# One of sixteen states without transposes, softplus with a second VectorE instruction, and the routed bias on VectorE

### What is the reference?

```python
# x: (4, 2048, 256)
x = x + layernorm(mamba(layernorm(x)))
x = x + layernorm(routed_ffn(layernorm(x)))

def mamba(x):            # d_inner 512, 16 states
    xr, z = split(x @ in_proj_w.T)
    xc = silu(causal_conv4(xr) + conv_b)
    dt_in, Bm, Cm = split(xc @ x_proj_w.T, [16, 32])
    dt = softplus(dt_in @ dt_proj_w.T + dt_proj_b)
    dA = exp(dt[..., None] * A)                      # A = -exp(A_log)
    dBx = dt[..., None] * Bm[:, :, None, :] * xc[..., None]
    h_t = dA_t * h_{t-1} + dBx_t                     # over the 2048 tokens
    y = (h_t * C_t).sum(states) + xc * D
    return layernorm((y * silu(z)) @ out_proj_w.T + x)

def routed_ffn(x):       # each position goes to one of 8 experts
    return x @ W[idx].T + b[idx]
```

### Which lines change?

State 7 of each chunk (`DIRECT`) leaves the common path. GpSimd multiplies u of all four blocks, channels on the partitions, by the row of B that is broadcast from DRAM, and writes the product into a `v` buffer. ScalarE writes that state's decays into the two `bx` banks, and the scan reads decays from PSUM and products from SBUF. Rows of B are stored with those of C and take their turn in the same ring of four row buffers. Of the softplus, max(x, 0) + ln(1 + exp(-|x|)), the exponent is now made by a second VectorE instruction, and ScalarE takes one exponential per block in place of an Abs per block and an exponential over all four. In the routed layer the bias matmul is gone; VectorE adds a bias row, loaded onto all partitions, while it moves the product out of PSUM, and the layer norm that follows reads SBUF. The tables that place the pieces, and the order of a tile's scatters and row copy, are changed too.

```diff
+DIRECT = (7,)
-    bc = nc.dram_tensor("c_scratch", [2, NS, T], F32, kind="Internal").ap()
+    bc = nc.dram_tensor("c_scratch", [2, 2 * NS, T], F32, kind="Internal").ap()
...
+            def times_b(j):
+
+                i = ROW_AT["B", j]
+                pool.wait_ge(u_done, ND * (j // G + 1))
+                if direct(j - NV):
+                    pool.wait_ge(scan_done, ND * (j - NV + 1))
+                else:
+                    pool.wait_ge(bx_done, ND * (j - NV + 1 - n_direct(j - NV + 1)))
+                pool.wait_ge(c_loaded[i % NCC], 16 * (i // NCC + 1))
+                nc.gpsimd.tensor_tensor(by_unit(v[j % NV]), u[:, :, :],
+                                        cc[:, i % NCC:i % NCC + 1, :].broadcast_to([P, ND, T]), ALU.mult).then_inc(bp_done, 1)
             def beside(c, g):
 
+                if g + 2 in DIRECT:
+                    times_b(G * c + g + 2)
...
                 elif what == "D":
-                    wait(act, filled["U"], NT * k)
-                    act.wait_ge(d_relu, count(job, k))
-                    nc.scalar.activation(spt[:, d, :], src[:], ACT.Abs, bias=dtb[:, d:d + 1]).then_inc(d_abs, 1)
+
+                    act.wait_ge(d_neg, count(job, k))
+                    nc.scalar.activation(spt[:, d, :], spt[:, d, :], ACT.Exp, bias=dtb[:, d:d + 1]).then_inc(sp_exp, 1)
...
-            def softplus_exp(k):
-                act.wait_ge(d_abs, ND * (k + 1))
-                nc.scalar.activation(spt[:], spt[:], ACT.Exp, scale=-1.0).then_inc(sp_exp, 1)
-
...
-                wait(act, scan_done, unit - NDA + 1)
-                nc.scalar.activation(dA[:, unit % NDA, :], dt[c % 2][:, d, :], ACT.Exp,
+                if direct(unit // ND):
+                    act.wait_ge(scan_done, unit - 1)
+                    nc.scalar.activation(bx[unit % 2][:], dt[c % 2][:, d, :], ACT.Exp,
+                                         scale=neg_a[:, d, g:g + 1]).then_inc(dp_done, 1)
+                    return
...
-                    if unit + LEAD < UNITS * NCH:
+                    if direct(unit // ND):
+                        decay(unit)
+                    if unit + LEAD < UNITS * NCH and not direct((unit + LEAD) // ND):
                         decay(unit + LEAD)
                     j = G * c + n // ND + 1
-                    if j < G * NCH:
+                    if j < G * NCH and not direct(j):
                         scale_u(j, n % ND)
...
-                    turn_v(c, n)
+                    if not direct(n // ND):
+                        turn_v(c, n)
...
-                    nc.tensor.matmul(both, ones_row, b_ffn[:, bass.ds(e, 1), :].broadcast_to([1, 2, DM]), start=True,
-                                     stop=False)
...
+                    wait(dve, filled["U"], NT * k)
+                    wait(dve, bp_done, n_direct(G * k))
+                    dve.wait_ge(d_relu, count(job, k))
+                    nc.vector.scalar_tensor_tensor(spt[:, d, :], dt[k % 2][:, d, :], -2.0, src[:], ALU.mult,
+                                                   ALU.add).then_inc(d_neg, 1)
...
-                nc.vector.tensor_tensor_scan(hb[:, g % HB, n % ND, :], dA[:, unit % NDA, :], bx[unit % 2][:],
+                if direct(unit // ND):
+                    dve.wait_ge(dp_done, ND * n_direct(unit // ND) + n % ND + 1)
+                    dve.wait_ge(bp_done, n_direct(unit // ND) + 1)
+                    decays, product = bx[unit % 2][:], by_unit(v[unit // ND % NV])[:, n % ND, :]
+                else:
+                    dve.wait_ge(da_done, n_ringed(unit) + 1)
+                    dve.wait_ge(bx_done, n_ringed(unit) + 1)
+                    decays, product = dA[:, n_ringed(unit) % NDA, :], bx[unit % 2][:]
+                nc.vector.tensor_tensor_scan(hb[:, g % HB, n % ND, :], decays, product,
...
+            def o_bias(k, turn_of, i, pair, e):
+
+                dve.wait_ge(g_mult, 2 * k + pair + 1)
+                wait(dve, scattered[(i - 3) % GB], 16 * BATCH * (turn_of + (i >= 3)))
+                nc.vector.tensor_tensor(by_batch(go[i % 3])[:, 2 * pair:2 * pair + 2, :],
+                                        po[i % 2][pair][:, :].rearrange("p (b o) -> p b o", b=2),
+                                        b_ffn[:, bass.ds(e, 1), :].broadcast_to([P, 2, DM]), ALU.add).then_inc(biased, 1)
+
             def o_stat(k, i, b):
                 wait(dve, o_aggr, BATCH * k)
-                dve.wait_ge(g_mult, 2 * k + b // 2 + 1)
-                nc.vector.bn_stats(o_stat_sb[:, b, :],
-                                   po[i % 2][b // 2][:, DM * (b % 2):DM * (b % 2 + 1)]).then_inc(o_stats, 1)
+                dve.wait_ge(biased, 2 * k + b // 2 + 1)
+                nc.vector.bn_stats(o_stat_sb[:, b, :], go[i % 3][:, DM * b:DM * (b + 1)]).then_inc(o_stats, 1)
```

More of the change, by code:

```diff
@@ L63 @@
 SUM_LATE = {
-    14: (0, 1), 15: (2,), 16: (3, 4, 5), 17: (6, 7, 8), 18: (9,), 20: (10,), 23: (11,), 25: (12, 13, 14),
-    28: (15, 16, 17)}
+    14: (0, 1), 15: (2, 3), 17: (4, 5, 6, 7), 18: (8, 9, 10), 20: (11,), 24: (12, 13, 14), 26: (15,), 27: (16,),
+    30: (17, 18), 31: (19, 20), 32: (21,), 33: (22,)}
 LAG = 11
 DVE_OUT = {
[5 rows of a table removed]
[5 rows of a table added]
 Y_OUT = {
-    10: (0,), 11: (1, 2), 13: (3,)}
+    10: (0,), 11: (1, 2), 12: (3,)}
 ACT_OUT = {
[3 rows of a table removed]
[3 rows of a table added]
 STATS = {
-    32: [(2, 1)], 34: [(2, 3)], 36: [(2, 0), (2, 2)], 39: [(1, 1), (1, 3)], 40: [(1, 2)], 43: [(1, 0)], 44: [(0, 0)],
-    47: [(0, 1), (0, 3), (0, 2)]}
+    3: [(2, 3)], 19: [(2, 1)], 30: [(2, 2)], 31: [(2, 0)], 34: [(1, 3), (1, 0)], 36: [(0, 1)], 37: [(1, 1)],
+    40: [(0, 2), (1, 2)], 41: [(0, 0)], 45: [(0, 3)]}
 APPLY = {
[L86 to L92, removed]
+    5: [(0, 0)], 16: [(0, 1)], 18: [(0, 2)], 19: [(0, 3)], 55: [(2, 2)], 58: [(2, 1)], 61: [(2, 0)], 62: [(2, 3)]}
+POOL_AT = {"x1_0": 0, "x1_1": 4, "halo": 4, "log_0": 8, "log_1": 8, "u_0": 9, "u_1": 11, "root": 12, "scale": 12,
+           "weight": 13, "bias": 15}
+AGGR_AT, SP_LOG = 47, 31
 PARAMS = [("eye", P), ("conv_w", ND * KC), ("conv_b", ND), ("dt_b", ND), ("A_log", ND * NS), ("D", ND)]
@@ L129, with rows_read, direct, n_direct @@
 LAST_IN = [[(job, k) for job, k in jobs_in_order() if bank_of(job, k) == i][-1] for i in range(NTURN)]
+def rows_read():
+    found = []
+    for c in range(NCH):
+        for g in range(G):
+            if G * c + g:
+                found.append(("C", G * c + g - 1))
+            if g + 2 in DIRECT:
+                found.append(("B", G * c + g + 2))
+    return found + [("C", G * NCH - 1)]
+ROWS = rows_read()
+ROW_AT = {row: i for i, row in enumerate(ROWS)}
+def direct(j):
+    return j % G in DIRECT
+def n_direct(j):
+    return sum(direct(i) for i in range(max(j, 0)))
+def n_ringed(unit):
+    return max(unit, 0) - ND * n_direct(max(unit, 0) // ND) - (max(unit, 0) % ND if direct(max(unit, 0) // ND) else 0)
+RINGED = [unit for unit in range(UNITS * NCH) if not direct(unit // ND)]
 def parts(tile, names):
@@ L251, in sandwich @@
         eps = cb_half[:, 1:2]
+        by_unit = lambda t: t[:, :, :].rearrange("p a b -> p (a b)").rearrange("p (d t) -> p d t", d=ND)
         flat = lambda t: t[:, :, :].rearrange("p a b -> p (a b)")
@@ L295, in sandwich @@
         t_out, x_out, c_read, xc_done = [sem(n) for n in ("t_out", "x_out", "c_read", "xc_done")]
-        xp_out, bt_out, d_relu, d_abs = [sem(n) for n in ("xp_out", "bt_out", "d_relu", "d_abs")]
+        xp_out, bt_out, d_relu, d_neg = [sem(n) for n in ("xp_out", "bt_out", "d_relu", "d_neg")]
         gated, o_out, z_tanh, z_done, u_out = [sem(n) for n in ("gated", "o_out", "z_tanh", "z_done", "u_out")]
@@ L305, in sandwich @@
         bx_done = sem("bx_done")
+        bp_done = sem("bp_done")
+        dp_done = sem("dp_done")
         state_saved = sem("state_saved")
@@ L328, in sandwich @@
         wf_loaded = sem("wf_loaded")
-        ones_set = sem("ones_set")
+        bf_loaded = sem("bf_loaded")
         row_set = sem("row_set")
@@ L345, in sandwich @@
         g_mult = sem("g_mult")
+        biased = sem("biased")
         o_stats = sem("o_stats")
@@ L432, in store_c, with load_row @@
                 sp.wait_ge(xp_out, k + 1)
-                sp.dma_start(bc[k % 2], dbl[R + NS:R + 2 * NS, :]).then_inc(bc_stored, 16)
-            def load_c(j):
-                wait(sp, hc_done, j - NCC + 1)
+                sp.dma_start(bc[k % 2], dbl[R:R + 2 * NS, :]).then_inc(bc_stored, 16)
+            def load_row(i):
+                what, j = ROWS[i]
+                if i >= NCC:
+                    read, of = ROWS[i - NCC]
+                    if read == "C":
+                        sp.wait_ge(hc_done, of + 1)
+                    else:
+                        sp.wait_ge(bp_done, n_direct(of) + 1)
                 sp.wait_ge(bc_stored, 16 * (j // G + 1))
-                src = bc[j // G % 2, j % G:j % G + 1, :].broadcast_to([P, T])
-                sp.dma_start(cc[:, j % NCC], src).then_inc(c_loaded[j % NCC], 16)
```

(60 more changed lines are left out.)

38 lines of the change are left out of this document (18 added, 20 removed), and 37 rows, old and new, of tables (ACT_OUT, DVE_OUT, PIECES).

### What did one profiled run look like?

How to read it: one execution, slowest core, us unless ns; L and a number is a source line. 1 busy time by engine, 2 the same in 40 slices (tenths; PEclk the granted TensorE clock), 3 DMA queues, 4 the chain that set the end, 5 groups by cost and what they waited for, 6 DMA issues and landing times. The chain is left out here.

```text
span 2002.7 us, 33722 instructions
## 1 busy us (share of the span) xinstructions
PE 1892.9 (95%) x11880; PEld 1443.3 (72%) x11881; DVE 1751.0 (87%) x2521; ACT 1761.5 (88%) x2880; POOL 1678.4 (84%) x945
## 2 busy tenths in 40 slices
PE   7889999999999999999999999999999998958996
PEld 4567778787777777777778787777777777745654
DVE  5888999999989999999999999989899998866675
ACT  2998999999999999999999999999999998846665
POOL 0598797989898998989898989898998989773766
PEclk9999999999999999999999999999999999988999
DMA  2111111121112111021212111211121110322231
GB/s 75 58 49 43 49 39 42 48 68 45 65 48 67 47 59 57 30 86 33 80 38 75 38 65 43 70 48 65 48 65 37 40 62 32 127 69 68 96 103 50
DMA packets 75844, 116.52 MB, mean 58 GB/s; under 512 B 12901, under 2 KB 38001, under 8 KB 75393
## 3 DMA queue, kind: packets, MB, share of 16 engines
q1 hardware_dynamic: 67442, 97.61, 15.6%
q0 software_dynamic: 8240, 16.81, 2.6%
HBM read 100.72 MB, written 20.99 MB: 61 GB/s over the span
## 5 line engine op out<-in xcount | busy, mean ns | idle before, releaser
L573 POOL TENSOR_TENSOR hb<-hb,cc 128x2048 f32<-128x2048 f32 x255 | 1161.1, 4556 | 57.6 <-DVE hb L1184 37.0
L1184 DVE TENSOR_TENSOR_SCAN hb<-dA,state,bx 128x512 f32<-128x512 f32 x768 | 946.8, 1265 | 68.4 <-PE bx L958 66.5
L734 ACT ACTIVATE dA<-dt,neg_a 128x512 f32<-128x512 f32 x1024 | 732.3, 715 | 40.7 <-DVE hb L1184 37.7
L746 ACT ACTIVATE v<-uT,bT 128x512 f32<-128x512 f32 x1020 | 726.5, 712 | 0.0
L958 PEld LDWEIGHTS bx<-params,v 128*128 128x128 f32 x4096 | 479.7, 141 | 291.3 <-issue 152.9
L958 PE MATMUL bx<-params,v 128*128 128x128 f32 x4096 | 622.1, 276 | 37.5 <-ACT v L746 20.2
L974 PE MATMUL y<-params,hb 128*128 128x128 f32 x4080 | 591.6, 274 | 7.7 <-POOL hb L573 7.6
L974 PEld LDWEIGHTS y<-params,hb 128*128 128x128 f32 x4080 | 475.6, 142 | 10.4 <-POOL hb L573 9.7
L1184 DVE TENSOR_TENSOR_SCAN hb<-dA,bx 128x512 f32<-128x512 f32 x256 | 301.2, 1207 | 39.0 <-PE bx L958 38.3
L907 PE MATMUL turn<-xr,conv_diag 128*128 128x512 f32 x384 | 187.0, 598 | 3.7 <-DVE xc L1139 3.7
L656 POOL DMA_INDIRECT out<-dt,row x92 | 92.4, 1005 | 59.9 <-DVE dt L1413 34.7
(11 more groups left out here) (171 smaller groups left out, 2118.5 us busy)
## 6 DMA issues: line engine op xcount, KB each, us to landing
cc<-c_scratch SPq DMA_DIRECT2D x256, 256.0 KB, 3.2
xf<-in_x SPq DMA_DIRECT2D x17, 512.0 KB, 3.6
xb<-in_x SPq DMA_DIRECT2D x15, 512.0 KB, 4.8
x_rows<-ob SPq DMA_DIRECT2D x15, 512.0 KB, 3.2
xc<-in_ffn_w SPq DMA_DIRECT2D x1, 2048.0 KB
out<-dt,row POOLq DMA_INDIRECT x92, 2.4
w_in<-in_in_w SPq DMA_DIRECT2D x1, 1024.0 KB, 6.9
w_out<-in_out_w SPq DMA_DIRECT2D x1, 512.0 KB, 5.6
```

The lines of the kernel that those rows point to most:

```text
L573: nc.gpsimd.tensor_tensor(hb[:, g % HB], hb[:, g % HB], cc[:, j % NCC:j % NCC + 1, :].broadcast_to([P, ND, T]), ALU.mult).then_inc(hc_done, 1)
L734: nc.scalar.activation(dA[:, unit % NDA, :], dt[c % 2][:, d, :], ACT.Exp, scale=neg_a[:, d, g:g + 1]).then_inc(da_done, 1)
L746: nc.scalar.activation(v[j % NV][:, m, :], uT[:, m, :], ACT.Copy, scale=bT[k % 2][:, m, s:s + 1]).then_inc(v_done, 1)
L1184: nc.vector.tensor_tensor_scan(hb[:, g % HB, n % ND, :], dA[:, unit % NDA, :], bx[unit % 2][:], state[:, n:n + 1] if c % PER else 0.0, ALU ...
```

### How long did it take before?

| | |
|---|---|
| time, median of 3 runs | 2007.0 us |
| profiled execution | 2004.51 us, span 2002.7 us |
| TensorE busy (weight loads apart) | 1892.9 us, 95% |
| ScalarE busy | 1761.5 us, 88% |
| VectorE busy | 1751.0 us, 87% |
| GpSimd busy | 1678.4 us, 84% |
| TensorE weight loads, beside the matmuls | 1443.3 us, 72% |

### Did it help?

The kernel now needs 5.6% more time.

The changed kernel takes 2120.05 us (median of 4 runs, 2115.63 to 2121.12); the kernel before took 2006.86 us beside it. The ratio is 1.0559, with a 95% interval of 1.054 to 1.0577: 113 us slower, where 28 us faster was forecast. Its profiled execution took 2120.78 us, its span is 2118.6 us.

A forecast was written before the change was run, and what follows sets the result against it. The prediction took TensorE to bound the steady chunks and, after the change, VectorE the routed end; 2007 us less 25 in the chunks and 3 in the end gave 1979 us, 8 times in 10 between 1962 and 1998.

The forecast's parts named there:

- TensorE is the limit, so its 2.4 us come off the chunk: Steady chunks: without state 7's 16 transposes a chunk falls from 109 to about 106.7 us, at most 38 us in all.
- the waits that were to shrink by half: Steady chunks: VectorE's 60.7 us on transposes, GpSimd's 92.8 on scans; halving gives 38 us, two thirds of that counted: 25.
- VectorE's 2.7 us fit into its idle time: Steady chunks: four added VectorE instructions of about 0.67 us bring it to 104.5 us, still under TensorE's 106.
- its rival: Steady chunks: VectorE keeps its idle time, so 2.7 us join every chunk: about 2050 us; chance of any slowdown 0.09.
- The stated way to the other side: Steady chunks: each scan still waits for its neighbours, adding 43 us, about 2050 us; chance of any slowdown 0.09.
- forecast 3 us less: Routed end: VectorE's two 0.67 us additions a tile replace TensorE's bias products; 3 us saved in all.
- sparing TensorE 2.2 us a tile: Routed end: bias products cost TensorE, busy 100.33 of 110 us, 46 us over the window, 2.2 us a tile.
- That VectorE would limit the end was forecast: Routed end: two 0.67 us additions join VectorE's about 5.5 us a tile, making it the limit, GpSimd's scatters close behind.
- the chunk was taken as 109 us: Steady chunks: rows that run once per chunk count 11 in 1200 us, so about 109 us each, TensorE busy 108.
- A routed tile was taken as 7.2 us: Routed end: a tile lasts 7.2 us or so, of which VectorE works about 5.5 us.

### Why was the prediction wrong?

**The main cause.** A chunk is 16 states of four scans each. Both new operations act in states 5 to 8, where VectorE (in states 5 and 6) had no idle time and ScalarE little (in the chunk looked at 1.2 us of 7.1 in state 5, less in the others), and they make exactly these states longer; at the places of the kernel before, the transposes that TensorE is spared give nothing back. A chunk's step, from its first scan to that of the next, was 106.7 us. With the bias on VectorE and the other pieces left at those old places it becomes 110.4 with the new softplus alone (+3.7), 110.9 with the direct state alone (+4.2) and 115.1 with both (+8.4); the changed kernel's new places win back 1.6, which leaves 113.5. That holds with both operations only: with one of them alone the new places are slower than the old (117.2 us for 110.4 with the softplus, 114.4 for 110.9 with the direct state), and the new places with neither were not run. The step, 6.8 us longer in the middle chunks and 97 us over all sixteen, is most of the 116 us by which the span grew. Another 13 us come from the routed end, and 5 us, not looked into, from the start.

**"TensorE is the limit, so its 2.4 us come off the chunk": failed.** It was read from a window of 350 us in which TensorE was busy 346.66. The transposes left as expected, 256 of them, but all from state 7, and the waits that were to shrink by half grew: in 1200 us VectorE's on the transposes from 60.7 to 73.3 us, GpSimd's on the scans from 92.8 to 109.1. What set state 7 with the direct state alone was ScalarE. In the common path it writes decays four units ahead and `v` one state ahead. For the direct state it can write a decay only when one of two PSUM banks is free, two scans earlier, and the program puts the decay at its own unit; so most of that work falls into the state itself. With the direct state alone and GpSimd's product made one slot earlier, ScalarE stood 35.6 us in 1200, 22 times, until a scan freed such a bank. In the chunk looked at its busy time in states 5 to 7 went from 5.94, 5.81 and 6.01 us to 2.60, 2.82 and 9.52, and state 7 from about 6 to 9.67 us, while its total work fell. In the changed kernel, in a chunk whose clock stayed at 1.00, ScalarE is busy 8.61 of state 7's 8.67 us. Two other explanations were tried and fell: taking away ScalarE's wait for GpSimd's product, 69.4 us in 1200, changed the step by 0.4 us, and moving the Abs instructions ahead of the decays left ScalarE busy 9.78 of 9.78 us in that state and no chunk's step shorter. More banks, or decays written earlier, were not tried, so which of the two holds ScalarE back is not shown.

The Trainium skill, in Perfetto Trace Analysis, section Identifying the Most-Contended Engine, says that the engine with the highest occupancy is the one to look for, but that matmul busy share is a poor measure of TensorE's distance from its peak; its section Optimization Strategy adds that kernels sometimes have regimes in which the most-contended engine changes. The rows bear out the last two: TensorE is recorded as busy for all of state 7 in the changed kernel, both where the state takes 8.67 us with the clock at 1.00 and where it takes 11.30 us with the clock partly at half, and the regimes here are single states.

**"VectorE's 2.7 us fit into its idle time": failed, and its rival was right for this part.** The size was right, 2.8 us per chunk (102.1 against 99.3 busy). The place was not looked at. VectorE's 7 us of idle time in a chunk lie in other states, 2.3 us of them in state 9; in states 5 and 6, where the softplus is, it was busy 7.13 of 7.13 and 5.81 of 5.81 us. With the new softplus alone these two states grew by 1.6 and 1.5 us, two new instructions of 0.69 us each. The stated way to the other side, VectorE keeping its idle time, named this with 43 us; with the new softplus and the routed bias alone the scans together took 52 us longer, the kernel 2075.2 us, and VectorE's idle time per chunk did not shrink (7.4 us before, 8.3 then).

**What the prediction did not see.** The softplus exponents are written over u. GpSimd's product reads u for the direct state, so the two parts of the change stand in each other's way: with both at the old places, taking GpSimd's product one slot earlier won 2.5 us a chunk (2151.6 to 2112.9 us). The new places avoid the wait by putting the softplus into state 6 and the output pieces into state 7. There ScalarE stood up to 9.1 us before the exponentials, state 8's transposes queued behind six pieces, and VectorE waited 1.73 us for them where the clock stayed at 1.00 and 4.1 to 5.7 where it fell. With the old softplus at the new places the kernel took 2125.3 us and without the direct state 2169.5: at those places undoing one part gives nothing back. How much the queue of pieces costs by itself is open, because the run that spread them made a new wait for a load.

The fall of TensorE's clock was not foreseen either. In the changed kernel the steps of the two chunks without a fall are 111.6 and 110.4 us, 4.8 and 3.6 more than the same chunks took before; those of the nine with one are 112.7 to 115.1. So about 3 us of such a step go with the fall, an estimate from chunks 3 to 13, and the rest of the loss is there without it.

**The routed end: forecast 3 us less, measured 13 us more.** A tile took 7.60 us before (its 23 additions start from 1824.4 to 1991.7 us) and 8.23 after (1926.5 to 2107.6). The group rows of the changed kernel, from 1990 to 2110 us, that answer to the bias matmuls of before:

```profile
L1480 DVE TENSOR_TENSOR dt<-y,xr 128x512 f32<-128x512 f32 x14 | 9.6, 688 | 0.4
L1480 DVE TENSOR_TENSOR dt<-turn,xr 128x512 f32<-128x512 f32 x14 | 9.6, 687 | 0.7
```

TensorE's share fell from 100.33 of 110 us to 71.65 of 120, VectorE's rose from 78.77 of 110 to 94.80 of 120. The saving was read from TensorE's busy share, and that was the first missed step: of the chain of work that ended last, between the first and the last of those additions, TensorE held 8% before, GpSimd 28% and transfers 21%, so sparing TensorE 2.2 us a tile could win little. That VectorE would limit the end was forecast, and it holds 61% of that chain after; that it would then be slower than the old limit was the second: 1.4 us a tile were added to an engine that already hands over to ScalarE and back for both layer norms of a tile. GpSimd's scatters waited 71.8 us for VectorE's last addition, 34.7 before. The nine other kernels, all with the bias on VectorE, have the same tile, 8.21 to 8.24 us. This is read from the traces; no run undid it.

**Smaller errors:** the chunk was taken as 109 us, from 11 instances in 1200 us; the starts of the scans give 106.7. A routed tile was taken as 7.2 us; it took 7.60.

### What carries over to other kernels?

A share of busy time over many steps says neither where the idle time lies nor who limits the step that a change touches: split the loop into its smallest repeating stages and read busy time there, before work is added. Here ScalarE ran ahead of the scans through a ring of seven buffers; a path that gave it two, and its work no earlier place, moved that work into the state itself, and a smaller total then cost time. Chunks of one execution that differ in the granted clock are a free experiment: compare them before a loss is put down to a wait. Two parts of a change that share a tile need a run each and one together.

### What did the runs show of the hardware?

The granted clock of TensorE, 1.00 from 170 to 1668 us in the kernel before, fell to 0.50 for 6.8 or 10.2 us in nine of chunks 3 to 13 of the changed kernel. From the start of state 6 to those falls TensorE's longest recorded idle gap was 0.15 to 0.36 us, and 0.83 in one chunk; it had a sequence of short transposes and softplus matmuls that waited for their banks. Matmuls are slower at that level: from 400 to 1600 us the output pieces (128x256) average 634 ns inside such stretches and 380 outside. The Trainium skill, in TensorE: Matmul & The Clock Gate, section What's actually happening, says that "the default state is throttled, and activity releases the throttle", with two levels; the trace shows these two, 1.2 and 2.4 GHz. No run kept the clock up, but chunks with and without a fall stand side by side in one execution. With the new softplus alone, the pieces at the places of the kernel before, state 7 takes 5.74 to 6.04 us with the clock at 0.98 or more and 7.48 or 7.49 with a mean of 0.83 or 0.84. With the direct state alone and GpSimd's product made earlier, state 7 takes 9.66 to 9.68 us with either: there the fall costs nothing, in a state in which ScalarE was busy 9.52 of 9.67 us.

ScalarE's decay takes 682 ns into a PSUM bank and 716 ns into SBUF. The Trainium skill, in ScalarE: Activation LUTs, section Step-by-step: what each stage is for, says that PSUM is the faster destination; the trace agrees, by 34 ns, which is small beside the 2.4 us that a scan waited at most for such a decay with the Abs moved.
